# Two state-space mixers: weights loaded inside the layer norms ahead of them, and three slots moved in the second mixer's schedule

### Which function is being tuned?

```python
    xn = _layernorm(x, axis=-1)
    x = x + _L0_attn_ref(xn, L0_attn_W_z, ...) + _L0_ffn_ref(xn, L0_ffn_controller, ...)
    xn = _layernorm(x, axis=-1)
    x = x + _L1_attn_ref(xn, L1_attn_fw_Win, ...) + _L1_ffn_ref(xn, L1_ffn_W_exp, ...)
```

```python
        def _mamba(x, Win, convw, convb, Wx, Wdt, bdt, Alog, Dp, Wout):
            xz = x @ Win
            xi, z = jnp.split(xz, 2, axis=-1)
            xi = jax.nn.silu(_causal_dwconv(xi, convw, convb))
            xdbc = xi @ Wx
            dt_in = xdbc[..., :DT_RANK]
            ...
            dt = jax.nn.softplus(dt_in @ Wdt + bdt)
            A = -jnp.exp(Alog)
            y = _selective_scan(xi, dt, A, Bm, Cm, Dp)
            return y * jax.nn.silu(z) @ Wout
```

### What was edited?

A tensor of 128 x 4096 floats, `k.early`, lives through the whole program. The first mixer keeps its gates in it, the experts their products, and the second mixer's largest weights are loaded into it. All weights of the first mixer, and those of the second except `wx`, are loaded by SyncE at the end of its program in the layer norm ahead of the mixer; that block ends when they have landed. The selector matrices of the first mixer are built by GpSimd at the start of the first layer norm. In the second mixer only the tensor `wx` is still cleared and loaded, and TensorE alone waits for it, at its first use; TensorE no longer waits for `setup`, and VectorE signals `setup` before it centres `wout` instead of after. Three items of the second mixer's schedule move by a slot.

```diff
+class FirstWeights:
+    def __init__(self, m, k):
...
+        self.loads = (
+            (self.taps[:], a["conv_w"].rearrange("(c p) k -> p c k", p=P)),
+            (self.alog[:], a["A_log"].rearrange("(c p) n -> p c n", p=P)),
...
+    def clear(self, dve):
+        return dve.memset(self.wpar[:], 0.0)
+
+class SecondWeights:
+    def __init__(self, m, k):
...
+        self.win = k.early[:, 0:2048].rearrange("p (c m) -> p c m", c=C)
+        self.wout = k.early[:, 2048:3072].rearrange("p (g e) -> p g e", g=mb)
+        self.wdt = k.early[0:96, 3072:4096].rearrange("p (w d) -> p w d", w=2)
...
-def layernorm(nc, k, src, load=None, save=None, before=None):
+def layernorm(nc, k, src, early, load=None, save=None, before=None):
...
                     before.load(sp, b * PB + q, b * (PB // 2) + q // 2, q % 2)
+            sp.wait_ge(cleared, 1)
+            for dst, src_ap in early.loads:
+                sp.dma_start(dst, src_ap).then_inc(early_loaded, 16)
+            sp.wait_ge(early_loaded, 16 * len(early.loads))
...
             pool.sem_inc(normed, 2)
+            if early.sel is not None:
+                selectors(pool, early.sel, sel_built)
...
+            early.clear(dve).then_inc(cleared, 1)
...
-        zs = m.sb("zs", [P, C, L])
+        zs = k.early[:].rearrange("p (c t) -> p c t", c=C)
...
-            selectors(pool, k.sel, sel_built)
             pool.sem_inc(pooled_ready, 1)
...
             act.preload_act_table_set("natural_log_exp_and_others")
-            act.wait_ge(loaded, LOADS)
             act.activation(ea[:], alog[:].rearrange("p c n -> p (c n)"), ACT.Exp).then_inc(ea_ready, 1)
...
-            inter = m.sb("inter", [P, KEPT, 4, E])
+            inter = k.early[:].rearrange("p (j q d) -> p j q d", j=4, q=4)
...
-                for g, at in enumerate(((12, 13), (29, 30), (44, 45), (55, 56))):
+                for g, at in enumerate(((12, 13), (29, 30), (43, 44), (55, 56))):
                     order += [(at[h], 2, ("z", p, g, h)) for h in range(2)]
             if p >= 1:
-                for n, s in enumerate((3, 6, 16, 23)):
+                for n, s in enumerate((3, 6, 17, 23)):
                     order.append((s, 0, ("out", p - 1, n % 2, n // 2)))
...
-                    for n, s0 in enumerate((6, 9, 19, 26)):
+                    for n, s0 in enumerate((6, 9, 20, 26)):
                         if s == s0:
                             keep_out(p - 1, n % 2, n // 2)
...
-                for s0, gate, shaped in ((14, 0, ()), (31, 1, ()), (40, None, (0, 1)), (46, 2, (2, 3)), (57, 3, ())):
+                for s0, gate, shaped in ((14, 0, ()), (31, 1, ()), (40, None, (0, 1)), (45, 2, (2, 3)), (57, 3, ())):
...
-            act.wait_ge(loaded, LOADS)
             act.activation(neg_a[:], neg_a[:], ACT.Exp).then_inc(ea_ready, 1)
...
-            dve.memset(wx[:], 0.0)
-            dve.memset(wdt[64:96, :, :], 0.0).then_inc(cleared, 1)
+            dve.memset(wx[:], 0.0).then_inc(cleared, 1)
...
-            dve.wait_ge(loaded, LOADS)
             dve.wait_ge(ea_ready, 1)
             dve.tensor_scalar(norm_s[:, 0, :], norm[:, 0, :], -0.5, None, ALU.mult)
             dve.tensor_scalar(norm_s[:, 1, :], norm[:, 1, :], 2.0, None, ALU.mult)
+            dve.tensor_scalar(neg_a[:], neg_a[:], -1.0, None, ALU.mult).then_inc(setup, 1)
             centre_wout(0)
-            dve.tensor_scalar(neg_a[:], neg_a[:], -1.0, None, ALU.mult).then_inc(setup, 1)
...
+                if p == 0 and first:
+                    pe.wait_ge(loaded, LOADS)
                 pe.wait_ge(u_ready, p * MB + 2 * pair + 2)
...
-            pe.wait_ge(loaded, LOADS)
-            pe.wait_ge(setup, 1)
             for hf in range(2):
                 mm = pe.matmul(y_bank[:, hf, :], k.ident[:], win[:, 0, 0:TT], start=True, stop=True)
```

More of the change, by code:

```diff
@@ L85, in selectors @@
                            pattern=[[-1, NS], [0, P]], channel_multiplier=1).then_inc(built, 1)
-def layernorm(nc, k, src, load=None, save=None, before=None):
+class FirstWeights:
+    def __init__(self, m, k):
+        a, self.sel = k.a, k.sel
+        self.wz, self.wout = m.sb("wz", [P, C, E]), m.sb("wout", [P, C, E])
+        self.wpar, self.wdt = m.sb("wpar", [P, C, P]), m.sb("wdt", [P, E])
+        self.taps, self.bdt = m.sb("taps", [P, C, KC]), m.sb("bdt", [P, C])
+        self.alog, self.dcol = m.sb("alog", [P, C, NS]), m.sb("dcol", [P, C])
+        r = 64
+        self.loads = (
+            (self.taps[:], a["conv_w"].rearrange("(c p) k -> p c k", p=P)),
+            (self.alog[:], a["A_log"].rearrange("(c p) n -> p c n", p=P)),
+            (self.bdt[:], a["b_dt"]), (self.dcol[:], a["D"]),
+            (self.wpar[:, :, 0:NS], a["W_par"][:, r + NS:r + 2 * NS].rearrange("(c p) m -> p c m", p=P)),
+            (self.wpar[:, :, 64:64 + r], a["W_par"][:, 0:r].rearrange("(c p) m -> p c m", p=P)),
+            (self.wdt[64:64 + r, :], a["W_dt"]),
+            (self.wz[:], a["W_z"].rearrange("(c p) m -> p c m", p=P)),
+            (self.wout[:], a["W_out"].rearrange("(c p) m -> p c m", p=P)))
+    def clear(self, dve):
+        return dve.memset(self.wpar[:], 0.0)
@@ new lines, with clear @@
+class SecondWeights:
+    def __init__(self, m, k):
+        a, self.sel = k.a, None
+        d2, r, mb = 512, 16, 4
+        self.win = k.early[:, 0:2048].rearrange("p (c m) -> p c m", c=C)
+        self.wout = k.early[:, 2048:3072].rearrange("p (g e) -> p g e", g=mb)
+        self.wdt = k.early[0:96, 3072:4096].rearrange("p (w d) -> p w d", w=2)
+        self.taps, self.small = m.sb("taps1", [P, 2, mb, KC]), m.sb("small1", [P, 2, 3, mb])
+        self.neg_a, self.norm = m.sb("neg_a1", [P, 2, mb * NS]), m.sb("norm1", [P, 2, C])
+        self.loads = [
+            (self.win, a["fw_Win"].rearrange("(c p) m -> p c m", p=P)),
+            (self.wout, a["fw_Wout"].rearrange("(c p) m -> p c m", p=P)),
+            (self.wdt[64:64 + r, 0, :], a["fw_Wdt"]), (self.wdt[64 + r:96, 1, :], a["fw_Wdt"]),
+            (self.norm[:], a["fwn"])]
+        for i, name in enumerate(("fw", "bw")):
+            self.loads += [(self.taps[:, i], a[name + "_convw"].rearrange("(c p) k -> p c k", p=P)),
+                           (self.small[:, i, 0, :], a[name + "_convb"]), (self.small[:, i, 1, :], a[name + "_bdt"]),
+                           (self.small[:, i, 2, :], a[name + "_D"]),
+                           (self.neg_a[:, i, :].rearrange("p (c n) -> p c n", n=NS),
+                            a[name + "_Alog"].rearrange("(c p) n -> p c n", p=P))]
+    def clear(self, dve):
+        return dve.memset(self.wdt[64:96, :, :], 0.0)
@@ L106, in layernorm @@
         loaded = [m.sem(f"loaded{i}") for i in range(B * PB)] if load is not None else None
+        cleared, early_loaded, sel_built = m.sem("cleared"), m.sem("early_loaded"), m.sem("sel_built")
         if before is not None:
@@ L289, in split_rows, with mixer0 @@
     dve.tensor_copy(parts[64:96, :], rest).then_inc(step, 1)
-def mixer0(nc, k, acc):
+def mixer0(nc, k, acc, w):
     R = 64
@@ L320, in mixer0 @@
         m = Mem(nc, ctx, "mix0")
[L321 to L324, removed]
+        wz, wout, wpar, wdt, taps, bdt, alog, dcol = w.wz, w.wout, w.wpar, w.wdt, w.taps, w.bdt, w.alog, w.dcol
         ea, neg_a, mask, keep = (m.sb(n, [P, C * NS]) for n in ("ea", "neg_a", "mask", "keep"))
@@ L349, in mixer0 @@
         mid, rest = dd[0:32, 0, 0:L // 2].bitcast(BF16), dd[0:32, 1, :]
-        (loaded, cleared, ea_ready, setup, rs_turned, rs_kept, tap0, tap_done, u_ready, par_ready, par_kept, split,
+        (ea_ready, setup, rs_turned, rs_kept, tap0, tap_done, u_ready, par_ready, par_kept, split,
          dt_ready, abs_done, exp_done, one_more, log_done, soft_step, soft_done, u_first, du_ready, shaped, step_ready,
-         rs_ready, mask_ready, saved, z_ready, gate_ready, y_step, gated, out_ready, added, sel_built,
+         rs_ready, mask_ready, saved, z_ready, gate_ready, y_step, gated, out_ready, added,
          pooled_ready, row_loaded, rows_stored, rows_kept, diag_ready) = (m.sem(n) for n in (
-             "loaded cleared ea_ready setup rs_turned rs_kept tap0 tap_done u_ready par_ready par_kept split "
+             "ea_ready setup rs_turned rs_kept tap0 tap_done u_ready par_ready par_kept split "
              "dt_ready abs_done exp_done one_more log_done soft_step soft_done u_first du_ready shaped step_ready "
-             "rs_ready mask_ready saved z_ready gate_ready y_step gated out_ready added sel_built "
+             "rs_ready mask_ready saved z_ready gate_ready y_step gated out_ready added "
              "pooled_ready row_loaded rows_stored rows_kept diag_ready").split())
         SETUP = 9
-        LOADS = 9 * 16
         block = ctx.enter_context(nc.Block())
@@ L376, in _ @@
         def _(sp):
[L377 to L389, removed]
             sp.sem_inc(rows_kept, 1)
@@ L520, in _ @@
         def _(dve):
-            dve.memset(wpar[:], 0.0).then_inc(cleared, 1)
             dve.memset(one[:], 1.0)
@@ L731, in _ @@
```

(24 more changed lines are left out.)

### Where does the old version spend its time?

One profiled execution on the slowest core, in us unless ns is written; L12 is line 12 of the kernel. 1 busy time (PEld: TensorE's weight loads), 2 busy tenths in 40 slices (PEclk: granted clock), 3 DMA queues, 4 the chain that ended last, 5 costly groups with the idle time before them and its releaser, 6 DMA issues. The chain is left out here.

```text
span 3421.8 us, 25114 instructions
## 1 busy us (share of the span) xinstructions
PE 2768.3 (81%) x7782; PEld 1183.2 (35%) x7782; DVE 2786.7 (81%) x2257; ACT 1775.4 (52%) x2375; POOL 2238.4 (65%) x1102
## 2 busy tenths in 40 slices
PE   6777777765667988888898888888898887688899
PEld 2222222454223333333333333333333332234344
DVE  6999999542349999999999999999999999588200
ACT  5766777222355656555655556555565654234211
POOL 3697399001329898898898899898898888401000
PEclk7899899878879999999999999899999999989899
DMA  1011011156525454554554554554555545321000
GB/s 65 31 47 39 20 50 55 39 188 238 183 76 184 173 183 168 184 176 166 189 186 159 194 184 165 185 176 164 190 180 176 188 173 202 111 83 50 13 19 25
DMA packets 164438, 451.46 MB, mean 132 GB/s; under 512 B 22833, under 2 KB 51697, under 8 KB 164273
## 3 DMA queue, kind: packets, MB, share of 16 engines
q1 hardware_dynamic: 158544, 428.89, 36.5%
q0 software_dynamic: 5760, 20.97, 1.5%
HBM read 414.94 MB, written 34.87 MB: 131 GB/s over the span
## 5 line engine op out<-in xcount | busy, mean ns | idle before, releaser
L1397 POOL TENSOR_TENSOR mix_prod<-mix_spread,mix_h 128x1024 f32<-128x1024 f32 x512 | 1355.1, 2649 | 205.8 <-DVE mix_h L1823 118.3
L1931 PE MATMUL mix_banks<-mix_prod,kept_ident 128*128 128x512 f32 x2048 | 1022.9, 624 | 63.2 <-POOL mix_prod L1397 35.2
L1447 ACT ACTIVATE mix_side_in<-mix_dt,mix_neg_a 128x1024 f32<-128x1024 f32 x384 | 437.3, 1141 | 283.1 <-DVE mix_h L1823 279.1
L1931 PEld LDWEIGHTS mix_banks<-mix_prod,kept_ident 128*128 128x128 f32 x2048 | 396.9, 198 | 481.5 <-issue 302.9
L1809 DVE TENSOR_TENSOR mix_banks<-mix_banks,mix_dtu 128x1024 f32<-128x1024 f32 x384 | 466.9, 1216 | 6.2 <-POOL mix_dtu L1387 4.7
L1823 DVE TENSOR_TENSOR_SCAN mix_h<-mix_side_in,mix_state,mix_banks 128x1024 f32<-128x1024 f32 x192 | 450.6, 2347 | 20.2 <-ACT mix_side_in L1447 3.0
L1823 DVE TENSOR_TENSOR_SCAN mix_h<-mix_side_in,mix_banks 128x1024 f32<-128x1024 f32 x192 | 439.1, 2287 | 22.8 <-ACT mix_side_in L1447 5.3
L410 POOL TENSOR_TENSOR mix_drive<-mix_drive,mix_du 128x1024 f32<-128x1024 f32 x128 | 304.8, 2397 | 146.7 <-ACT mix_drive L481 146.5
L1921 PE MATMUL mix_banks<-mix_parts,kept_sel 96*128 96x512 bf16 x384 | 154.6, 403 | 221.3 <-DVE mix_h L1823 214.5
L1407 POOL TENSOR_TENSOR mix_side_in<-mix_spread,mix_dtu 128x512 f32<-128x512 f32 x256 | 326.7, 1276 | 0.1
L633 DVE TENSOR_TENSOR_SCAN mix_h<-mix_banks,mix_state,mix_drive 128x1024 f32<-128x1024 f32 x128 | 296.2, 2340 | 9.7 <-POOL mix_drive L410 5.0
(11 more groups left out here) (270 smaller groups left out, 4409.1 us busy)
## 6 DMA issues: line engine op xcount, KB each, us to landing
mix_spread<-par_rows SPq DMA_DIRECT2D x640, 512.0 KB, 3.9
mix_c_row<-c_rows SPq DMA_DIRECT2D x40, 512.0 KB, 3.5
exa_f<-f SPq DMA_DIRECT2D x32, 512.0 KB, 6.7
slot_outputs<-exa_inter POOLq DMA_DIRECT2D x32, 512.0 KB, 7.4
ln_zp<-slot_outputs SPq DMA_DIRECT2D x8, 2048.0 KB, 8.0
first_acc<-xT SPq DMA_DIRECT2D x8, 512.0 KB, 7.4
x_scratch<-first_acc POOLq DMA_DIRECT2D x8, 512.0 KB, 3.2
fw_scratch<-mix_res SPq DMA_DIRECT2D x8, 512.0 KB, 5.5
```

The source lines that it names most:

```text
L1397: pool.tensor_tensor(prod[:, un % 2, :], spread[:, i % SLOTS, :], h[:, un % HR, :], ALU.mult).then_inc(prod_ready, 1)
L1447: act.activation(drive[un % 2] if pooled(un) else side_in[:, un % 2, :], dt[:, at // NS, :], ACT.Exp, scale=neg_a[:, way(p), at:at + 1]).t ...
L1931: mm = pe.matmul(y_bank[:, hf, :], k.ident[:], half(prod[:, un % 2, :], hf), start=False, stop=True, skip_group_check=True)
```

### How long did it take before?

| | before |
|---|---|
| median of 3 runs | 3428.57 us (3422.34 to 3428.93) |
| the profiled execution | 3423.55 us, span 3421.8 us |
| VectorE busy | 2786.7 us (81%) |
| TensorE matmul busy | 2768.3 us (81%) |
| GpSimd busy | 2238.4 us (65%) |
| ScalarE busy | 1775.4 us (52%) |
| DMA | 451.46 MB, mean 132 GB/s |

### What was predicted before the run?

At both mixer starts no engine was taken to bound the kernel: all wait behind one semaphore released by the last weight transfer. 6.4 + 16 + 3 = 25.4 us off 3428.6 gave about 3403 us, range 3393 to 3415.

### Faster or slower?

The kernel now needs 1.0% less time.

| | before | after |
|---|---|---|
| median | 3426.77 us (3422.34 to 3428.93) | 3389.99 us (3385.64 to 3390.75) |
| ratio | | 0.9897, 95% interval 0.9884 to 0.9910 |
| span of the profiled execution | 3421.8 us | 3389.0 us |

A forecast was written before the change was run, and what follows sets the result against it.

The forecast's parts named there:

- 6.4 us off the first mixer's start: First mixer's start: early weights end ScalarE's wait, 5.1 us; selectors built in the layer norm, about 1.3 us more.
- 16 off the second mixer's: Second mixer's start: TensorE begins with the block; ScalarE's first projection copy could come 17.7 us earlier, 16 us taken.
- The direction: Whole kernel: faster, chance 0.92; within 0.2%, 0.06; slower, 0.02.
- the term for the slots: Second mixer's passes: output projection one slot later removes part of VectorE's 11.3 us waits; 3 us off, silu's move counted against.
- The fear about the silu: Second mixer's passes: silu one slot earlier has less room behind its bank, offsetting part of the slots' gain; no separate size.
- The named way to a slower kernel: Second mixer's eight passes: moved slots make ScalarE's decays late for VectorE's scans, 4 us each, 32 in all; slower 0.02.
- The two parts: First mixer's start: ScalarE's wait for the last load, 5.1 us, and VectorE's operation slowed beside GpSimd's selectors, about 1.3 us.
- The second part: First mixer's start: moving GpSimd's selector building into the layer norm speeds one VectorE operation, about 1.3 us off.
- The allowance for VectorE's small operations being held up by GpSimd: Second mixer's start: GpSimd's selectors, still built there, might delay VectorE's small operations, so 16 us taken instead of 17.7.

### Why was the prediction wrong?

The forecast was a sum of three terms: 6.4 us off the first mixer's start, 16 off the second mixer's and 3 for the moved slots, 25.4 in all. The direction and the first two terms came out near; the sum was too small. The measured 36.8 us (30.8 to 39.8) put the time at 3389.99 us, under the range that began at 3393. The two traces differ by 32.8 us, and the terms are judged by those.

- The step that failed is the term for the slots. The prediction saw VectorE stand 11.3 us in nine gatings for TensorE's sums, took it that a part of this would go and that the silu's move would cost something, and wrote 3 us. The scans of the second mixer became 10.3 us shorter in the two traces. With the three slots put back in the changed kernel they lasted 1941.12 us, as before (1941.19), and the kernel took 3399.3 us, 0.9929 of the one before against 0.9897. With the slots moved and nothing else, the kernel before became 5.8 to 12.0 us faster. Single traces scatter by several us here; what repeats in every trace of a kernel with the moves is 7.25 us from the output projection and 1.5 to 2.3 us from the silu.
- Of the nine gatings one, of 4.6 us, lies behind the last scan, where no slot can help. Of the other eight, seven, 6.5 us, stand at one place, slot 17, where the projection lay in TensorE's order ahead of the sum that the gating needs, and they went altogether, not in part; the eighth, 0.3 us, stood alone at another slot. Asking which instruction stood ahead of that sum would have pointed to the one slot that clears the seven. The output projection's move alone took 8.2 to 16.8 us off.
- The fear about the silu had, by the traces, the wrong sign. Its old slot made VectorE wait for ScalarE's decays seven times, 8.3 us; moved alone, it left five such waits one slot earlier, 4.9 us. That is some 2 us in the traces and too little to be seen in the time: two sets of runs gave 0.9994 (0.9980 to 1.0007) and 1.0002 (0.9992 to 1.0013) of the kernel before. The named way to a slower kernel, decays made late by 4 us in every pass, was not seen: those five waits are 0.8 to 1.1 us each.
- First mixer: 6.4 us were forecast. The row of small operations ended 6.6 us earlier and the first scan 6.2 us earlier (4.9 in another trace of the same program). The two parts were read from a 5.13 us wait for the loads, which is gone, and a 1.53 us operation, which takes 0.18. No run put this mixer's loads back, so that part rests on the rows alone. The second part depends on the first: with the loads early and GpSimd's building of the selector matrices back in the mixer, two operations were held up instead of one, and TensorE began 3.17 us later, not 1.3.
- Second mixer: 16 us forecast, 17.6 measured. The allowance for VectorE's small operations being held up by GpSimd was not needed: of VectorE's small operations at this start only the centring of `wout` met GpSimd's selectors, and nothing waits for that any more. With the loads and the old waits back in the mixer, the first scan came 13.9 us later. With the loads early, but `setup` signalled behind the centring and TensorE waiting for it, it came 8.1 us later. The two losses overlap, and the early loads need the new order: without it they gave 9.5 of the 17.6 us.
- The loads in the layer norms cost nothing that can be seen: the first mixer starts at 44.58 us after against 44.55 before, and from the last scan of the first mixer to the start of the second it is 336.5 us against 336.6.

The main cause of the measured outcome is the second mixer's start, 17.6 of the 32.8 us by the traces; the main cause of the miss is the 7.25 us at slot 17 of seven passes, from a projection that no longer stands ahead of a sum that VectorE waits for.

### What carries over to other kernels?

A wait that repeats at the same place of every pass can be worth its whole sum once the instruction ahead of its releaser is named and can be moved (6.5 us of waits gave 7.25 here); a wait that moves with the item may come back one slot earlier (the silu: 4.9 for 8.3 us), so its pass has to be read to the end. Where weights stand ahead of a block, split the wait by need first, then move the loads: with the loads left in the mixer, the split and the order that goes with it gave 11.7 of 17.6 us. Compare traces slot by slot before a total is believed: the total of the scans differed by 6.9 us between kernels with the same slots, while the seven differences at slot 17 were the same in all of them. Count waits in the window where the change acts; one long wait behind the last pass made up 4.6 of 11.3 us.

### What was not expected of the hardware?

Small operations of VectorE were held for up to the length of a GpSimd instruction: 2.00 and 1.50 us for 32 elements a partition beside the three selector instructions, which took 6.29 us, so 2.1 each, and 0.17 and 0.19 us without. The Trainium skill says of this, in "SBUF — State Buffer", section "Who interferes with whom", that VectorE in a mode with two ports contends with GpSimd for a shared pair, and that the later one blocks for the whole instruction. The trace agrees for a `tensor_scalar`, which that section names: it began 0.04 us after a selector instruction and took 2.00 us. The section also says that VectorE with two SBUF inputs contends only with a GpSimd instruction that reads SBUF; the selectors read as well as write, and the 1.50 us operation is a `tensor_tensor`, which agrees.

TensorE, idle for 9.2 us, began the second mixer at a granted clock of 0.50 (its level of 1.2 GHz), whichever matmuls came first: with four of them, 3.75 us, moved away, ScalarE's second copy of a projection came only 1.8 us earlier, since TensorE's first 3.5 us ran at 0.50 either way.

The first mixer's start differs between traces of one program (66.87 and 68.14 us), and between two programs that are the same there (67.70 and 63.91), with TensorE granted 0.80 and 0.86 from 95 to 112 us of those last two. What sets it was not tried.

The time of one program also goes with the granted clock: of ten executions of the kernel before with the three slots moved, two with a mean granted clock of 0.924 and 0.925 took 3419.81 and 3420.71 us, one at 0.930 took 3409.09. Among 25 executions of the kernel before the order is less plain (3419.05 and 3430.6 us both at 0.928), and no run shows which of the two follows the other.
